# Projecting and rotating the first batch's keys and first queries inside the last step of a kernel's first half

### Which function is being tuned?

```python
B, L, D, H, KV, HD = 8, 512, 256, 16, 4, 64
xn = layernorm(x)                                   # x is 8 x 512 x 256, f32

def attention(xn):
    q, k, v = xn @ Wq, xn @ Wk, xn @ Wv             # 16 query heads, 4 key and value heads of 64
    q = q * cos + rotate_half(q) * sin              # rotate_half swaps halves of 32, one negated
    k = k * cos + rotate_half(k) * sin
    s = q @ k.T / 8 + slope[h] * (key_position - query_position)
    return (softmax(s) @ v) @ Wo

def ffn(xn):                                        # mixture of depths
    idx = top_k(xn @ w_router, 256)                 # half of the 512 tokens
    y = gelu(xn[idx] @ W1 + b1) @ W2 + b2
    return xn with sigmoid(score) * y added at idx

out = x + attention(xn) + ffn(xn)
```

### What does the change do?

The tiles and semaphores that the rotation uses move into `Kept`, which outlives both halves; in the first half their memory holds the weights' staging area and the batches' `x` and `xn`. At the head of the last step of the first half TensorE projects the first batch's keys into the two `bank_xt` banks and, after its wait for the selected rows, the first queries into `bank_row` and `bank_sel0`. VectorE, the DMA queue, ScalarE and GpSimd do the rest of their rotation and splitting in that step. In the second half the rows of constants are shared: VectorE fills one of keys and two of queries, ScalarE three of keys and later two of queries. The low part of `Wo` moves from VectorE to GpSimd, its load from the SyncE queue to ScalarE's; the second queries and the values come first on TensorE there, and VectorE turns the third queries after the first three maxima of group 1.

```diff
 # phase_one, SyncE
+            if n is None and f is None:
+                sp.wait_ge(kept.k_mul, 4)
...
+                swap_halves(sp, kswapped, kept.ks[:, 0:2].bitcast(F32), kept.kswap_in)
+                sp.wait_ge(kept.q_mul, 4)
+                swap_halves(sp, kept.swapped, kept.qs[:, 0, 2:4].bitcast(F32), kept.swap_in)
+                sp.wait_ge(kept.q_sum, 2)
+                sp.dma_start(kept.swapped[ROW_SLOPE:ROWS, 0], dram["key_rows"]).then_inc(kept.keyrows_in, 16)
 # phase_one, GpSimd (after the step's gl)
+                for i in range(2):
+                    pool.wait_ge(kept.k_hi, i + 1)
+                    pool.tensor_tensor(kept.ks[:, 2 + i], kept.ks[:, 2 + i].bitcast(F32),
+                                       kept.ks[:, i].bitcast(F32), ALU.subtract).then_inc(kept.k_lo, 1)
...
 # phase_one, ScalarE (after the step's gh, before its yh)
+                for i in range(2):
+                    act.wait_ge(kept.k_sum, i + 1)
+                    act.activation(kept.ks[:, i], kept.ks[:, 2 + i].bitcast(F32), ACT.Copy).then_inc(kept.k_hi, 1)
+                for i in range(2):
+                    act.wait_ge(kept.q_sum, i + 1)
+                    act.activation(kept.qs[:, 0, i], kept.straight[:, i], ACT.Copy).then_inc(kept.q_hi, 1)
 # phase_one, VectorE: all of turn_first() comes before the step's yl and rs
+            for i in range(2):
+                dve.wait_ge(kept.k_mm, i + 1)
+                dve.tensor_tensor(ks[:, 2 + i].bitcast(F32), bank_xt[i][:], kept.cos[:], ALU.mult).then_inc(kept.k_mul, 1)
+                dve.tensor_tensor(ks[:, i].bitcast(F32), bank_xt[i][:], kept.sin[:], ALU.mult).then_inc(kept.k_mul, 1)
...
+            dve.wait_ge(kept.kswap_in, 16 * 4)
...
+            dve.wait_ge(kept.swap_in, 16 * 4)
+            for i in range(2):
+                dve.wait_ge(kept.q_mul, 4)
+                dve.tensor_tensor(straight[:, i], straight[:, i], kept.swapped[:, i],
+                                  ALU.subtract).then_inc(kept.q_sum, 1)
 # phase_one, TensorE (before the step's W1 product)
+                    for i in range(2):
+                        project(pe, bank_xt[i], kept.Wkh, kept.Wkl, kept.xT, 2 * i, kept.k_mm)
                 pe.wait_ge(sel_done, 2 * b + 1)
+                if n is None and f is None:
+                    pe.wait_ge(gt_done, RT * B)
+                    for i in range(2):
+                        project(pe, bank_q[i], kept.Wqh, kept.Wql, kept.xT, 2 * i, kept.q_mm)
 # phase_two, SyncE
-        swap_keys(0)
-        swap_queries(0)
         place_k1(0, 0, 0)
         for n in range(2):
             place_q1(0, 0, n)
+        sp.wait_ge(rows_set, 3)
+        sp.wait_ge(key_rows, KV - 1)
+        swap_queries(1)
+        place_k1(1, 0, 1)
         place_k2(0, 0, 0)
         place_q2(0, 0)
...
 # phase_two, GpSimd
+        pool.wait_ge(w_hi, 1)
+        pool.tensor_tensor(flat(Wol), stage, flat(Woh).bitcast(F32), ALU.subtract).then_inc(w_lo, 1)
 # phase_two, VectorE
-        for g in range(KV):
-            dve.tensor_copy(k1[ROW_SLOPE:ROWS, g], keyrows[ROW_SLOPE:ROWS, :]).then_inc(rows_set, 1)
...
+        dve.tensor_copy(k1[ROW_SLOPE:ROWS, 0], keyrows[ROW_SLOPE:ROWS, :]).then_inc(rows_set, 1)
+        for g in range(2):
+            dve.tensor_copy(q1[ROW_SLOPE:ROW_MAX, g], slope_columns(g)).then_inc(rows_set, 1)
...
         for n in range(2):
-            turn_keys(0, n)
-        for n in range(2):
-            turn_queries(0, 0, 0, n)
-        for n in range(2):
-            sum_keys(0, n)
-        for n in range(2):
-            sum_queries(0, n)
-        for n in range(2):
             turn_queries(1, 0, 1, n)
         for i in range(UNITS):
-            if i == TT:
+            if i == TT + 2:
                 for n in range(2):
                     sum_queries(1, n)
             maxima(0, 0, i, FIRST[i % 2])
         negate(0)
+        for i in range(UNITS - AHEAD):
+            maxima(0, 1, i, FIRST[i % 2])
         for n in range(2):
             turn_queries(2, 0, 2, n)
-        for i in range(UNITS - AHEAD):
-            maxima(0, 1, i, FIRST[i % 2])
-        dve.wait_ge(w_hi, 1)
-        dve.tensor_tensor(flat(Wol), stage, flat(Woh).bitcast(F32), ALU.subtract).then_inc(w_lo, 1)
 # phase_two, TensorE
+        for n in range(2):
+            queries(1, n)
+        for half in range(2):
+            values(half, (bank_o, bank_d)[half])
+        pe.wait_ge(rows_set, 3)
+        pe.wait_ge(key_rows, KV - 1)
         for i in range(UNITS):
             maxima(0, 0, i, FIRST[i % 2], 1)
+            if i in (TT, TT + 1):
+                after_query(1, i - TT)
+                queries(2, i - TT)
```

More of the change, by code:

```diff
@@ L60, in __init__, with sems @@
         self.Wvh, self.Wvl = sb("Wvh", [P, DK, KV * HD], F32R), sb("Wvl", [P, DK, KV * HD], F32R)
+        self.work, self.slopes = sb("work", [P, 8 * L]), sb("slopes", [P, H])
+        self.slopes_in, self.keyrows_in = (ctx.enter_context(nc.semaphore(n)) for n in ("slopes_in", "keyrows_in"))
+        self.qs = sb("qs", [P, 2, 4, L], F32R)
+        self.ks = self.work[:, 0:4 * L].bitcast(F32R).rearrange("p (n l) -> p n l", n=4)
+        self.straight = self.work[:, 4 * L:6 * L].rearrange("p (n l) -> p n l", n=2)
+        self.swapped = self.work[:, 6 * L:8 * L].rearrange("p (n l) -> p n l", n=2)
+        def sems(*names):
+            return (ctx.enter_context(nc.semaphore("rope_" + n)) for n in names)
+        self.q_mm, self.q_mul, self.swap_in, self.q_sum, self.q_hi, self.q_lo = sems(
+            "q_mm", "q_mul", "swap_in", "q_sum", "q_hi", "q_lo")
+        self.k_mm, self.k_mul, self.kswap_in, self.k_sum, self.k_hi, self.k_lo = sems(
+            "k_mm", "k_mul", "kswap_in", "k_sum", "k_hi", "k_lo")
 def load_xt(sp, dram, kept, b):
@@ L65, in load_xt, with project, swap_halves @@
                  dram["xt"][b].rearrange("a p k l -> p a (k l)").bitcast(F32)).then_inc(kept.xt_in, 16)
+def project(pe, bank, wh, wl, xT, head, done):
+    columns = slice(head * HD, (head + 2) * HD)
+    i = 0
+    for w, part in ((wh, 0), (wl, 0), (wh, 1)):
+        for k in range(DK):
+            last = pe.matmul(bank[:], w[:, k, columns], xT[:, part, k], start=(i == 0), stop=(i == 3 * DK - 1))
+            i += 1
+    last.then_inc(done, 1)
+def swap_halves(sp, dst, src, done):
+    for i in range(4):
+        j = i ^ 1
+        sp.dma_start(dst[i * HALF:(i + 1) * HALF], src[j * HALF:(j + 1) * HALF]).then_inc(done, 16)
 def flat(w):
@@ L93, in phase_one @@
     mhalf = sb("mhalf", [P, TT])
-    x, xn, res = (sb(n, [P, 2, TT, D]) for n in ("x", "xn", "res"))
+    x, xn = (kept.qs[:, n].bitcast(F32).rearrange("p n l -> p (n l)")
+             .rearrange("p (a t d) -> p a t d", a=2, t=TT) for n in range(2))
+    res = sb("res", [P, 2, TT, D])
     xh, xl = sb("xh", [P, 2, TT, D], F32R), sb("xl", [P, 2, TT, D], F32R)
@@ L113, in phase_one @@
     bank_y = [ps("bank_y"), bank_h[0]]
+    bank_q = [bank_row, bank_sel[0]]
+    kswapped = kept.qs[:, 1, 0:2].bitcast(F32)
     bank_back = [bank_h[1], bank_y[0]]
@@ L377, in compare, with turn_first @@
                                                  accum_out=rk[:, par, 1, t:t + 1]).then_inc(cmp_done, 1)
+        def turn_first():
+            straight, ks, qs = kept.straight, kept.ks, kept.qs
+            dve.wait_ge(late_in, LATE)
+            dve.wait_ge(attn_lo, 3)
+            for i in range(2):
+                dve.wait_ge(kept.k_mm, i + 1)
+                dve.tensor_tensor(ks[:, 2 + i].bitcast(F32), bank_xt[i][:], kept.cos[:], ALU.mult).then_inc(kept.k_mul, 1)
+                dve.tensor_tensor(ks[:, i].bitcast(F32), bank_xt[i][:], kept.sin[:], ALU.mult).then_inc(kept.k_mul, 1)
+            dve.wait_ge(res_done, B)
+            for i in range(2):
+                dve.wait_ge(kept.q_mm, i + 1)
+                dve.tensor_tensor(straight[:, i], bank_q[i][:], kept.cos[:], ALU.mult).then_inc(kept.q_mul, 1)
+                dve.tensor_tensor(qs[:, 0, 2 + i].bitcast(F32), bank_q[i][:], kept.sin[:],
+                                  ALU.mult).then_inc(kept.q_mul, 1)
+            dve.wait_ge(kept.kswap_in, 16 * 4)
+            for i in range(2):
+                heads = ks[:, 2 + i].bitcast(F32)
+                dve.tensor_tensor(heads, heads, kswapped[:, i], ALU.subtract).then_inc(kept.k_sum, 1)
+            dve.wait_ge(kept.swap_in, 16 * 4)
+            for i in range(2):
+                dve.wait_ge(kept.q_mul, 4)
+                dve.tensor_tensor(straight[:, i], straight[:, i], kept.swapped[:, i],
+                                  ALU.subtract).then_inc(kept.q_sum, 1)
         def step(n, f, b, par):
             second = isinstance(n, int) and n == 1
+            if n is None and f is None:
+                turn_first()
             if f is not None:
@@ L494, in step @@
                     pe.wait_ge(w_lo, 1)
+                if n is None and f is None:
+                    pe.wait_ge(kept.xt_in, 16)
+                    pe.wait_ge(attn_lo, 3)
```

(105 more changed lines are left out.)

25 lines of the change are left out of this document (13 added, 12 removed).

### Where does the old version spend its time?

The page is one execution under the profiler, slowest core; times in us unless marked ns, Lnnn a source line. Parts: engine busy times, 40 slices in busy tenths (PEclk is TensorE's granted clock), DMA queues, the critical chain, the costliest instruction groups (busy, mean ns, idle before and its releaser), DMA issues.

```text
span 1155.6 us, 17885 instructions
## 1 busy us (share of the span) xinstructions
PE 1082.7 (94%) x5456; PEld 712.2 (62%) x5456; DVE 837.5 (72%) x1255; ACT 552.6 (48%) x811; POOL 739.9 (64%) x404
## 2 busy tenths in 40 slices
PE   3889994699999999999999999999999999999997
PEld 3889993455566656655566556565655565556453
DVE  7999955767767776878687868786878687867632
ACT  4646551144454444545454545454545454545553
POOL 3466541156866685768576857685758575858675
PEclk8999997689999999999999999999999999999999
DMA  5523123664527452745274527452745274525400
GB/s 196 196 97 131 70 74 99 144 168 107 112 49 181 100 116 53 175 96 130 55 172 97 130 57 170 97 130 60 168 97 129 62 166 98 127 64 128 105 16 18
DMA packets 86427, 128.37 MB, mean 111 GB/s; under 512 B 27498, under 2 KB 45420, under 8 KB 85872
## 3 DMA queue, kind: packets, MB, share of 16 engines
q1 hardware_dynamic: 86384, 127.85, 45.4%
HBM read 22.43 MB, written 16.78 MB: 34 GB/s over the span
## 4 chain that ended last, share of the span: by engine, by line
PE 75%; DVE 5%; issue 2%; SPq 1%; DMA 1%; POOL 1%; ACT 0%; DVEq 0%; POOLq 0%; ACTq 0%
PE a_bank_o L1268 20%; PE a_bank_s L1254 12%; PE a_bank_m L1229 10%; PE a_bank_s L1255 10%; PE a_bank_f L1165 8%; PE a_bank_f L1194 7%; PE a_bank_d L1279 5%; PE a_bank_f L1182 2%; DVE a_straight L1022 2%; DVE a_mx L1045 2%; DVE a_ks L1037 1%; DMA a_swapped<-a_qs 1%; POOL a_psum L861 0%; DVE a_q L1001 0%; ACT a_p L964 0%
## 5 line engine op out<-in xcount | busy, mean ns | idle before, releaser
L1045 DVE TENSOR_REDUCE a_mx<-a_bank_m 128x2 f32<-128x1024 f32 x251 | 306.3, 1220 | 214.8 <-PE a_bank_m L1229 214.0
L964 ACT ACTIVATE a_p<-a_bank_s 128x1024 f32<-128x1024 f32 x256 | 262.6, 1026 | 358.4 <-PE a_bank_s L1255 343.0
L861 POOL TENSOR_TENSOR a_psum<-a_psum,a_p 128x1024 f32<-128x1024 f32 x128 | 309.2, 2415 | 23.5 <-ACT a_p L964 17.8
L857 POOL TENSOR_TENSOR a_psum<-a_p 128x1024 f32<-128x1024 f32 x64 | 157.3, 2457 | 249.4 <-PE a_bank_d L1279 130.6
L1268 PE MATMUL a_bank_o<-a_p,a_v 128*64 128x512 f32 x1024 | 252.6, 609 | 0.1
L1254 PE MATMUL a_bank_s<-a_q,a_k 68*128 68x512 f32 x512 | 219.5, 429 | 2.7 <-DVE a_mx L1045 1.4
L1255 PE MATMUL a_bank_s<-a_q,a_k 128*128 128x512 f32 x512 | 204.0, 399 | 0.0
L1229 PE MATMUL a_bank_m<-a_k,a_q 66*128 66x512 f32 x502 | 166.1, 412 | 23.6 <-DVE a_mx L1045 16.6
L1254 PEld LDWEIGHTS a_bank_s<-a_q,a_k 68*128 68x128 f32 x512 | 97.0, 189 | 135.1 <-issue 85.7
L1268 PEld LDWEIGHTS a_bank_o<-a_p,a_v 128*64 128x64 f32 x1024 | 63.8, 137 | 121.0 <-issue 118.0
L1229 PEld LDWEIGHTS a_bank_m<-a_k,a_q 66*128 66x128 f32 x502 | 90.7, 192 | 56.7 <-DVE a_mx L1045 29.5
(11 more groups left out here) (158 smaller groups left out, 1636.9 us busy)
## 6 DMA issues: line engine op xcount, KB each, us to landing
a_q<-a_qs SPq DMA_DIRECT2D x128, 256.0 KB, 4.4
a_swapped<-a_qs SPq DMA_DIRECT2D x128, 128.0 KB, 2.3
a_q<-a_qs SPq DMA_DIRECT2D x128, 128.0 KB, 2.3
a_k<-a_ks SPq DMA_DIRECT2D x96, 128.0 KB, 4.0
kept_xT<-scratch_xt SPq DMA_DIRECT2D x8, 1024.0 KB, 5.2
x<-in_x SPq DMA_DIRECT2D x8, 512.0 KB, 4.1
scratch_xt<-xTh SPq DMA_DIRECT2D x8, 512.0 KB, 4.5
scratch_xt<-xTl SPq DMA_DIRECT2D x8, 512.0 KB, 5.2
```

Of the source, the lines that this page charges most:

```text
L857: pool.tensor_tensor(psum[:], p[:, 0], p[:, 1], ALU.add).then_inc(psum_done, 1)
L861: pool.tensor_tensor(psum[:], psum[:], p[:, kt], ALU.add).then_inc(psum_done, 1)
L964: act.activation(p[:, kt], bank_s[:], ACT.Exp).then_inc(exp_done, 1)
L1045: dve.tensor_reduce(mx[:, parity, 2 * i:2 * i + 2], bank[:], axis=AX.X, op=ALU.max).then_inc(max_done, 1)
```

### How fast was the old version?

| | |
|---|---|
| Median of 3 runs | 1159.81 us (1158.39 to 1160.76) |
| Profiled execution, its own time | 1157.43 us |
| Span of that execution | 1155.6 us |
| TensorE matmuls busy | 1082.7 us (94%) |
| VectorE busy | 837.5 us (72%) |
| ScalarE busy | 552.6 us (48%) |
| GpSimd busy | 739.9 us (64%) |
| Mean granted TensorE clock | 0.975 |

### Did it help?

New time over old: 0.9863, so faster.

The changed kernel takes 1143.84 us (median of 4 runs, 1142.72 to 1144.74), against 1159.80 us for the kernel before, timed beside it: ratio 0.9863, 95% interval 0.9846 to 0.9880, 16.0 us less. Its profiled execution took 1142.94 us with a span of 1141.2 us.

The account below looks back on a forecast made before the run. TensorE was taken to bound the kernel nearly everywhere except in the passage between its halves. First exponential 23.6 us earlier, about 3.5 us given back, net 20 us saved: 1140 us, between 1134 and 1148.

Parts of the forecast that it names:

- The price in the first half: Last step of the first half: 24 projection matmuls of 0.23 us on TensorE delay its end by about 5.3 us.
- the rest hidden in idle time: Last step of the first half: VectorE idles 11.66 us, enough for twelve operations and two swaps; ScalarE is busy only 7.02.
- A swap that lands too late: Last step: late swaps hold up the last feed-forward some 15 us; low-clock prelude wins only 12: 1163 us, slower, chance 0.03.
- The shorter prelude: Start of the second half, without the first rotation: first exponential near 208.5 us, 23.6 us earlier than 232.09.
- second queries and values: TensorE at the start of the second half's prelude, from about 182.8 us: about 6 us at the full clock.
- wait for the placement of the first queries: TensorE before the first maxima of the second half: put at 0.
- eleven maxima with what lies between: Prelude: eleven maxima at 1.16 us with two sums, a transposition and waits between them, about 18 us.
- first scores up to the exponential: End of the prelude, after the maxima: about 1.5 us.
- this fall: TensorE's clock falls again in the shorter prelude: projections and values cost up to 9 us more, gain about 11 us.
- What is given back: After the first units begin: the third queries' late swap holds VectorE, and through the maxima TensorE, for about 3.5 us.

### Why was the prediction right?

**The main cause.** The first keys' and queries' rotation, a chain through TensorE, VectorE, two swaps by DMA, ScalarE and a placement by DMA, no longer stands between the halves. From the end of the first half to the first exponential it took 55.7 us before and 31.3 us after, 24.4 us less, at a price of 4.8 us in the first half. With the rotation alone moved and the old order kept behind it, the kernel took 1147.64 us, 9.6 us below the kernel before (1157.19 us); with the new order alone and the rotation put back, 1155.16 us, 2.0 us below, which the interval does not tell from nothing; with both, 14.3 us below on that chip (1143.07 against 1157.35 us), 16.0 us in the first comparison. The move is thus the larger part by the times. In the profile the new order alone does more than its time says: its fourth exponential is 10.1 us ahead of the kernel before, and where its timed runs lose the rest is open.

**The price in the first half: right.** The forecast was 24 matmuls of 0.23 us, 5.3 us of delay, and the rest hidden in idle time. The first half ended 4.8 us later. A swap that lands too late, the step that was to turn the sign, did not happen, but only just, and that was luck. VectorE's two sums of the queries took 3.05 us beside GpSimd's work on the feed-forward (last section), where the two sums of the keys had taken 1.29 us. ScalarE, which splits the queries behind these sums, began the last feed-forward's first high part 0.56 us after its products were done and the second just in time, 0.08 us after the first had ended. The forecast looked for idle time on VectorE (11.66 us) and on ScalarE each by itself and left 0.1 us in the chain of the two.

**The shorter prelude: the mechanism was right, the size 4 us too hopeful.** The first exponential was forecast at 208.5 us and came at 212.49. The terms, from TensorE's start at 182.20 us:

| term | forecast | measured |
|---|---|---|
| second queries and values | about 6 | 7.4 |
| wait for the placement of the first queries | 0 | 1.1 |
| eleven maxima with what lies between | about 18 | 19.6 |
| first scores up to the exponential | about 1.5 | 2.2 |

In three of them the TensorE clock shows: queries and values were reckoned at the full clock, and the granted clock was 0.80 in that stretch and 0.67 in the next. Of the two projections between the maxima (six matmuls each) the first took 2.56 us instead of 1.39 and left VectorE idle for 2.19 us; in the second, from 199.53 to about 201.4 us, the matmuls became shorter again. The prediction named this fall as a case of its own, put up to 9 us on it and saw a gain of 11 us there. The clock did fall, and the price was far smaller: the three terms are 3.7 us over the forecast together. The wait was put at nothing and took 1.1 us (2.5 us in a second profile of the same kernel): the placement took 7.0 us because the 1 MB load of `Wo` ran beside it. With that load issued later it took 2.9 us and the first maxima came 1.25 us earlier. The Trainium skill's page "DMA: Bandwidth & Descriptors", section "Issuing engines are not separate DMA queues", says that transfers started by different engines run on the same 16 DMA engines and interleave; the two landing times agree.

**What is given back: right.** The forecast was that the third queries, turned after the eleven maxima, get their swap late and cost about 3.5 us behind the first exponential. The lead shrank by 3.2 us (19.60 to 16.44): VectorE waited 2.35 us for the swap, and one of the two sums behind it took 0.75 us more than in the kernel before. With the third queries turned before the last three maxima, the first four exponentials took 10.4 us and not 13.1.

**What the prediction left open.** It did not say which part of the change earns the gain. In the profiles the parts overlap: at the fourth exponential the lead is 12.0 us with the move alone (241.98 - 229.98), 10.1 us with the new order alone and 16.4 us with both. The times do not show this overlap (9.6 and 2.0 us alone, 14.3 with both). Sharing the rows of constants is worth nothing that can be seen once the rotation is moved: with all eight rows on VectorE the kernel took 1143.80 us, and the first maxima came as early. What the new order adds once the move is made, 4.4 us at the fourth exponential and 4.6 us by the timed medians (1147.64 against 1143.07 us), comes, as far as the chain of waits shows, from the values, the third queries' projection and the low part of `Wo` taken out of line: 5.06, 4.83 and 2.21 us stood on the chain without it. These three were not run one by one.

**What it put at nothing.** Every later batch is 0.3 us longer in the changed kernel (116.2 against 115.9 us), about 2.2 us in all, and the products with `Wo` are what is longer: 282 ns for one matmul on the mean and not 276. Every kernel with a part of the change shows this, so the comparisons among them cannot tell where it comes from; its cause is open.

### What carries over to other kernels?

Between two halves that a barrier divides, the first chain of the second half can start in the last step of the first, where engines idle. Look there for idle time long enough, along the whole chain that passes from engine to engine and not on each engine by itself: here the busiest engine's added work was the price (4.8 us), and the chain fitted by 0.1 us. Run the parts of a rearrangement one by one: sharing the rows between two engines was worth nothing here once other work hid them. A transfer that others wait for lands later beside a large one that is needed much later (7.0 us and not 2.9); moving the large one away did not make this kernel shorter, since its next step met other work.

### What was not expected of the hardware?

**The clock falls after the same idle stretch in one profile and not in another.** TensorE idles for about 1.5 us here at the same place of the program; the changed kernel, then the kernel with the third queries turned earlier:

```profile
282.96 0.73 PE L1307 MATMUL a_bank_m<-a_k,a_q 66*128 66x512 f32 x2 [1.53 <-DVE a_mx L1140]
...
283.44 0.73 PE L1307 MATMUL a_bank_m<-a_k,a_q 66*128 66x512 f32 x2 [1.57 <-DVE a_mx L1140]
```

Busy time by window behind it, changed kernel (columns: length, busy time of TensorE, its weight loads, VectorE, ScalarE and GpSimd, clock, DMA):

```profile
285.00:287.00 2.00, 2.00 (x11) 0.81 (x8) 2.00 (x3) 1.17 (x2) 2.00 (x3) 1.00 0.00 0
```

The kernel with the third queries turned earlier, same window:

```profile
285.00:287.00 2.00, 2.00 (x8) 0.71 (x6) 2.00 (x3) 0.63 (x1) 2.00 (x3) 0.50 0.00 0
```

The granted clock stays at 1.00 (2.4 GHz) in the one and falls to 0.50 (1.2 GHz) in the other. The chain of waits has twelve matmuls of the weighted values there; changed kernel:

```profile
283.69 2.73 PE a_bank_o L1346 x12
```

With the third queries turned earlier:

```profile
284.16 4.38 PE a_bank_o L1346 x12
```

This fall costs 1.65 us, and the others seen here 1.6 to 1.7 us each. They come at different batches in different profiles, also in the kernel before, so a difference of one or two such steps between two profiles need not be the kernels' own.

**VectorE and GpSimd hold each other up.** One sum of two operands in SBUF (128 x 512) took 0.68 us alone and 2.76 us when it began 0.15 us after a GpSimd sum; GpSimd's timeline of the changed kernel:

```profile
216.78 2.36 POOL L952 TENSOR_TENSOR a_psum<-a_p 128x1024 f32<-128x1024 f32 x1 [11.95 <-ACT a_p L1062]
```

The VectorE sum of 216.93 us ended at 219.69, 0.55 us after GpSimd's: it lasted as long as the GpSimd operation and little longer. The kernel before has a like meeting:

```profile
237.28 2.01 DVE L1022 TENSOR_TENSOR a_straight<-a_straight,a_swapped 128x512 f32<-128x512 f32 x1
```

So only the difference of 0.75 us is a part of the 3.2 us given back. The same took half of what the later load of `Wo` had won (two sums of 2.40 us and not 1.28), and most of the margin in the first half: the two sums of the queries at 173.13 us took 3.05 us beside GpSimd's work on the feed-forward, which began at 169.82 us; two like sums at 168.83 us, all but the last 0.3 us ahead of it, 1.29 us.

```profile
169.82 5.82 POOL L294 TENSOR_TENSOR gl<-g,gh 128x512 fp32r<-128x512 f32 x4 [13.74 <-ACT gh L350]
```

GpSimd loses by it too: these four operations took 5.39 us in the kernel before, and 6.29 us in the kernel with all rows of constants on VectorE, where VectorE's two sums took only 2.39 us. There TensorE waited 0.24 us for GpSimd, and the last step was 0.5 us longer than in the changed kernel.

The Trainium skill's page "SBUF — State Buffer", section "Who interferes with whom", says that a VectorE instruction with two SBUF inputs contends with a GpSimd instruction that reads SBUF; the durations agree.
